# Expert weight chunks cast to bf16 in DRAM ahead of use, and slot rows transposed later

## The diff under test

Internal DRAM tensors hold 151 chunks (87 of the 128 gate/up chunks, all 64 down chunks) as bf16. GpSimd's queue fills them by DMAs from DRAM to DRAM, at most two in flight: 6 beside the key/value blocks, 8 beside each of 15 pairs, 3 beside the last pair, 6 beside the output projection, 16 beside the shared expert's gate/up chunks. The rounds read a cast chunk instead of the f32 one where there is one. The gather of a block of slot rows is issued behind the shared chunk and the cast, and its transposes come three chunks later (`XLATE`); the shared down stage gets four staging buffers in place of two. The diff, cut:

```diff
+XLATE = 3
+NU = 4
+CAST_PAIR = 8
+N_CAST = 6 + CAST_PAIR * (NPAIR - 1) + 3 + 6 + NC1
+
+N_CAST1 = N_CAST - NE * NC2
+CASTS = [(cc, ex) for cc in range(NC1) for ex in sorted((0, 4, 2, 6, 1, 5, 3, 7)[
+    :N_CAST1 * (cc + 1) // NC1 - N_CAST1 * cc // NC1])]
+CASTS += [(cc, ex) for cc in range(NC1, NC1 + NC2) for ex in range(NE)]
+CAST_AT = {c: k for k, c in enumerate(CASTS)}
...
+        self.d_cast = [dram(f"cast_dram{k}", [128, 4096], BF16) for k in range(N_CAST)]
...
-        self.stg = [at(f"stg{i}", [128, 1024], F32, W8 + 4 * KB * i) for i in range(2)]
+        self.stg = [at(f"stg{i}", [128, 1024], F32, R1 + 4 * KB * i) for i in range(NU)]
...
 def gp_program(e, m, S):
+    n_cast = 0
+    def cast():
+        nonlocal n_cast
+        cc, ex = CASTS[n_cast]
+        if n_cast >= 2:
+            e.wait_ge(S[f"cast{n_cast % 2}"], 16 * (n_cast // 2))
+        src = m.d_wgu[ex, cc] if cc < NC1 else m.d_wdn[ex, cc - NC1]
+        e.dma_start(out=m.d_cast[n_cast], in_=src).then_inc(S[f"cast{n_cast % 2}"], 16)
+        n_cast += 1
...
+        if 3 <= n < 9:
+            cast()
...
+        if pair >= 1:
+            for j in range(CAST_PAIR):
+                e.wait_ge(S["sc"], 48 * (pair - 1) + 40 // CAST_PAIR * j + 1)
+                cast()
...
+    for j in range(3):
+        e.wait_ge(S["sc"], 48 * (NPAIR - 1) + 8 * j + 1)
+        cast()
...
+    for i in range(6):
+        e.wait_ge(S["wm"], 4 * (i + 1))
+        cast()
...
+    rows(0)
     for k in range(NC1):
         e.wait_ge(S["rwc"], 2 * (k + 1))
         shared(8 + k)
+        cast()
+        if 1 <= k - XLATE + 1 < NSB:
+            rows(k - XLATE + 1)
...
+    e.wait_ge(S["cast0"], 16 * ((N_CAST + 1) // 2))
+    e.wait_ge(S["cast1"], 16 * (N_CAST // 2))
     for cc in range(NC1 + NC2):
         for ex in range(NE):
...
-            src = m.d_wgu[ex, cc] if cc < NC1 else m.d_wdn[ex, cc - NC1]
+            if (cc, ex) in CAST_AT:
+                src = m.d_cast[CAST_AT[cc, ex]]
+            else:
+                src = m.d_wgu[ex, cc] if cc < NC1 else m.d_wdn[ex, cc - NC1]
             e.dma_start(out=m.ring[ex], in_=src).then_inc(S[f"rg{ex}"], 16)
```

More of the change, by code:

```diff
@@ L30 @@
 NC2 = 8
+XLATE = 3
[6 more added lines that the diff above has]
+CASTS += [(cc, ex) for cc in range(NC1, NC1 + NC2) for ex in range(NE)]
+assert len(CASTS) == N_CAST
+CAST_AT = {c: k for k, c in enumerate(CASTS)}
 class Mem:
@@ L291, in gp_program, with rows @@
     e.wait_ge(S["xls1"], 64)
-    for k in range(NC1):
[L293 to L302, removed]
+    for j in range(3):
+        e.wait_ge(S[f"x1s{j}"], (48, 48, 32)[j])
+    def rows(b):
+        if b >= 1:
+            e.wait_ge(S["tt"], 16 + 2 * b)
+        e.indirect_dma_start(m.xrow, None, m.d_xln,
+                             bass.IndirectOffsetOnAxis(ap=m.slot_sb[:, 2 * b:2 * b + 1], axis=0)
+                             ).then_inc(S["xr"], 16)
+    rows(0)
+    for k in range(NC1):
         e.wait_ge(S["rwc"], 2 * (k + 1))
         shared(8 + k)
+        cast()
+        if 1 <= k - XLATE + 1 < NSB:
+            rows(k - XLATE + 1)
+    for b in range(NC1 - XLATE + 1, NSB):
+        rows(b)
+    e.wait_ge(S["cast0"], 16 * ((N_CAST + 1) // 2))
+    e.wait_ge(S["cast1"], 16 * (N_CAST // 2))
     for cc in range(NC1 + NC2):
@@ L386, in sp_program @@
         e.wait_ge(S[f"x1s{j}"], (48, 48, 32)[j])
-    e.wait_ge(S["xls0"], 64)
-    e.wait_ge(S["xls1"], 64)
-    e.wait_ge(S["tt"], 16)
+    e.wait_ge(S["rwc"], 2 * NC1)
     def half_in(u):
-        e.dma_start(out=m.stg[u % 2], in_=m.d_x1[:, u * 1024:(u + 1) * 1024]).then_inc(S[f"ul{u % 2}"], 16)
-    half_in(0)
-    half_in(1)
+        e.dma_start(out=m.stg[u % NU], in_=m.d_x1[:, u * 1024:(u + 1) * 1024]).then_inc(S[f"ul{u % NU}"], 16)
+    for u in range(NU):
+        half_in(u)
     for u in range(16):
         e.wait_ge(S["da"], 4 * (u + 1))
[L398 to L404, removed]
+        e.dma_start(out=m.d_res[:, u * 1024:(u + 1) * 1024], in_=m.stg[u % NU]).then_inc(S[f"us{u % NU}"], 16)
+        if u >= 1 and u + 3 < 16:
+            e.wait_ge(S[f"us{(u - 1) % NU}"], 16 * ((u - 1) // NU + 1))
+            half_in(u + 3)
+    for j in range(NU):
+        e.wait_ge(S[f"us{j}"], 64)
     e.wait_ge(S["bk"], NSB * NC1)
@@ L612, in pe_program, with turn_rows @@
     mm(m.ps_l[1][:, 0:64], m.ones_w, m.ohot, True, True).then_inc(S["rkp"], 1)
+    def turn_rows(b):
+        e.wait_ge(S["xr"], 16 * (b + 1))
+        turn(16 + 2 * b, m.xrow, 0)
+        turn(17 + 2 * b, m.xrow, 1)
     for k in range(NC1):
@@ L632, in pe_program @@
             t.then_inc(S["rwc"], 1)
[L633 to L637, removed]
+        if k >= XLATE:
+            turn_rows(k - XLATE)
     e.wait_ge(S["hh"], 2 * NC1)
@@ L650, in pe_program @@
             t.then_inc(S["dmm"], 1)
+        if NC1 + q - XLATE < NSB:
+            turn_rows(NC1 + q - XLATE)
     e.wait_ge(S["eb"], 1)
@@ L804, in act_program, with copy_rows @@
     xs3 = m.xsT.rearrange("p (c t) -> p c t", c=NDC)
+    def copy_rows(b):
+        e.wait_ge(S["tt"], 16 + 2 * b + 2)
+        e.copy(xs3[:, 8:16, b * 128:(b + 1) * 128], m.ps_t[1].rearrange("p (c t) -> p c t", c=8)
+               ).then_inc(S["xt1"], 1)
     for k in range(NC1):
@@ L811, in act_program @@
             e.activation(m.s1[th], m.ps_w[th], AF.Silu).then_inc(S["si"], 1)
[L812 to L816, removed]
+        if k >= XLATE:
+            copy_rows(k - XLATE)
+    for b in range(NC1 - XLATE, NSB):
+        copy_rows(b)
     score = m.slot_sb.bitcast(F32)
@@ L824, in copy_h @@
         e.wait_ge(S["tt2"], NSB * c + b0 + w // 128)
+        if g == 0:
+            for j in range(NU):
+                e.wait_ge(S[f"us{j}"], 64)
         e.copy(m.hT[:, c * NSL + b0 * 128: c * NSL + b0 * 128 + w], m.ps_t[g % 2][:, 0:w]).then_inc(S["hv"], 1)
@@ L830, in copy_h_after @@
             copy_h(4 * (n // NSB) + b // 4)
-    e.wait_ge(S["us0"], 128)
-    e.wait_ge(S["us1"], 128)
+    e.wait_ge(S["xls0"], 64)
+    e.wait_ge(S["xls1"], 64)
     for n in range(NSB * NC1):
@@ L1058, in dve_program, with copy_rows @@
     xs3 = m.xsT.rearrange("p (c t) -> p c t", c=NDC)
+    def copy_rows(b):
+        e.wait_ge(S["tt"], 16 + 2 * b + 1)
+        e.tensor_copy(xs3[:, 0:8, b * 128:(b + 1) * 128], m.ps_t[0].rearrange("p (c t) -> p c t", c=8)
+                      ).then_inc(S["xt0"], 1)
     for k in range(NC1):
@@ L1064, in dve_program @@
                             ALU.mult).then_inc(S["hh"], 1)
[L1065 to L1069, removed]
+        if k >= XLATE:
+            copy_rows(k - XLATE)
     for n in range(64):
         u = n // 4
-        r = m.stg[u % 2][:, (n % 4) * 256:(n % 4 + 1) * 256]
+        r = m.stg[u % NU][:, (n % 4) * 256:(n % 4 + 1) * 256]
         if n % 4 == 0:
-            e.wait_ge(S[f"ul{u % 2}"], 16 * (u // 2 + 1))
+            e.wait_ge(S[f"ul{u % NU}"], 16 * (u // NU + 1))
         e.wait_ge(S["dmm"], n + 1)
         e.tensor_tensor(r, m.ps_w[n % 4][:, 0:256], r, ALU.add).then_inc(S["da"], 1)
+        if n % 8 == 7 and NC1 + n // 8 - XLATE < NSB:
+            copy_rows(NC1 + n // 8 - XLATE)
     score = m.slot_sb.bitcast(F32)
-    e.wait_ge(S["us0"], 128)
-    e.wait_ge(S["us1"], 128)
+    e.wait_ge(S["xls0"], 64)
+    e.wait_ge(S["xls1"], 64)
     for n in range(NSB * NC1):
```

## The computation

```python
x = x + attn(layernorm(x), Wq, Wk, Wv, Wo)      # x (2, 4096, 2048), 32 heads of 64, 8 kv heads
h = layernorm(x)
logits = h @ router_w                            # 8 experts, all weights f32 2048 x 2048
score = sigmoid(max(logits)); e = argmax(logits)
he = silu((h*score) @ gate_w[e]) * ((h*score) @ up_w[e])
shared = silu(h @ shared_gate_w) * (h @ shared_up_w) @ shared_down_w
x = x + he @ down_w[e] + shared
```

## Where the time went without the edit

| | before |
|---|---|
| time, median of 3 (range) | 3124.65 us (3117.53 to 3157.9) |
| profiled execution | 3119.11 us, span of its slowest core 3117.6 us |
| spans of the 8 cores | 3067.7 to 3117.6 us |
| mean granted TensorE clock, core 7 | 0.864 of full speed |
| busy: PE, PEld, DVE, ACT, POOL | 77%, 42%, 30%, 31%, 7% |
| chain that ended last | PE 49%, DMA 35%, ACT 7% |
| DRAM traffic of a core | 581.20 MB read, 45.11 MB written |

### Profiler output for the unedited kernel

The page is one execution under the profiler, slowest core; times in us unless marked ns, Lnnn a source line. Parts: engine busy times, 40 slices in busy tenths (PEclk is TensorE's granted clock), DMA queues, the critical chain, the costliest instruction groups (busy, mean ns, idle before and its releaser), DMA issues.

```text
span 3117.6 us, 45058 instructions; the slowest of 8 cores (3067.7 to 3117.6 us)
## 1 busy us (share of the span) xinstructions
PE 2398.7 (77%) x14050; PEld 1318.4 (42%) x14050; DVE 926.7 (30%) x1564; ACT 971.4 (31%) x1385; POOL 223.9 (7%) x340
## 2 busy tenths in 40 slices
PE   2999799999999889599987676676676766566654
PEld 1444323333333234244676454454454544444443
DVE  5666646665666554211111000000010100000000
ACT  2333378888888842111101111111111110000000
POOL 0000000000000000111000000000010000121111
PEclk8999999999999989799999787678788777766676
DMA  9354400000200354855576988979899899999997
GB/s 144 51 72 62 48 15 14 15 8 15 41 15 8 55 143 162 135 107 111 129 178 139 151 137 146 157 133 160 148 154 158 142 159 166 192 206 191 193 195 178
DMA packets 108961, 360.77 MB, mean 116 GB/s; under 512 B 12240, under 2 KB 67152, under 8 KB 78288
## 3 DMA queue, kind: packets, MB, share of 16 engines
q0 software_dynamic: 60544, 284.75, 54.5%
q1 hardware_dynamic: 48208, 73.12, 7.6%
HBM read 581.20 MB, written 45.11 MB: 201 GB/s over the span
## 4 chain that ended last, share of the span: by engine, by line
PE 49%; DMA 35%; ACT 7%; issue 6%; DVE 2%; another core or an unknown queue 1%; POOL 0%; ACTq 0%; DVEq 0%; POOLq 0%; SPq 0%
DMA places<-wgu_l 18%; PE ps_w L674 14%; DMA places<-wdn_l 12%; PE ps_w L430 11%; ACT pslot L769 6%; PE ps_sc L430 5%; PE ps_ca L430 4%; PE ps_v L430 4%; PE ps_q L430 3%; PE ps_cb L430 3%; PE ps_k L430 2%; DMA res_dram<-stg 1%; PE ps_ssq L430 1%; PE ps_sum L430 1%; DMA stg<-x_dram 1%
## 5 line engine op out<-in xcount | busy, mean ns | idle before, releaser
L674 PE MATMUL ps_w<-places,xsT 128*128 x3840 | 592.1, 314 | 276.0 <-DMA places<-wgu_l 257.9
L769 ACT ACTIVATE pslot<-ps_sc,consts_sb 128x1024 bf16<-128x1024 f32 (+15 forms) x768 | 615.7, 854 | 92.4 <-PE ps_sc L430 77.4
L674 PEld LDWEIGHTS ps_w<-places,xsT 128*128 128x128 bf16 x3840 | 419.8, 110 | 429.1 <-issue 310.0
L674 PE MATMUL ps_w<-places,hT 128*128 x1920 | 328.4, 346 | 211.3 <-DMA places<-wdn_l 186.9
L839 ACT ACTIVATE sl<-ps_w,slot_sb 128x128 f32<-128x128 f32 x240 | 88.2, 368 | 905.6 <-PE ps_w L674 905.6
L674 PEld LDWEIGHTS ps_w<-places,hT 128*128 128x128 bf16 x1920 | 232.3, 121 | 307.2 <-issue 239.5
L1086 DVE SCALAR_TENSOR_TENSOR h<-ps_w,slot_sb,sl 128x128 bf16<-128x128 f32 x240 | 84.1, 350 | 805.0 <-ACT sl L839 805.0
L430 PE MATMUL ps_sc<-qslot,k_sb 64*128 64x512 bf16 (+15 forms) x1536 | 254.3, 325 | 33.2 <-ACT pslot L769 27.5
L430 PE MATMUL ps_ca<-pslot,v_sb 128*128 128x512 bf16 (+15 forms) x768 | 247.9, 326 | 26.6 <-DVE pslot L980 24.3
L430 PE MATMUL ps_cb<-pslot,v_sb 128*128 128x512 bf16 (+15 forms) x768 | 241.1, 318 | 0.0
L430 PE MATMUL ps_w<-xlnT,places 128*128 128x512 bf16 x1024 | 225.2, 381 | 0.0
(11 more groups left out here) (127 smaller groups left out, 1935.3 us busy)
## 6 DMA issues: line engine op xcount, KB each, us to landing
places<-wgu_l POOLq DMA_DIRECT2D x128, 1024.0 KB, 23.4
places<-wdn_l POOLq DMA_DIRECT2D x64, 1024.0 KB, 28.0
places<-sgu_l POOLq DMA_DIRECT2D x16, 1024.0 KB, 11.4
yc_dram<-yst SPq DMA_DIRECT2D x24, 640.0 KB, 37.4
xown<-xbt POOLq DMA_DIRECT2D x5, 2048.0 KB, 19.6
wqslab<-wq_l POOLq DMA_DIRECT2D x16, 512.0 KB, 6.1
wo_sb<-wo_l POOLq DMA_DIRECT2D x4, 2048.0 KB, 15.9
xt<-xtok SPq DMA_DIRECT2D x8, 1024.0 KB, 5.7
```

The source lines that it names most:

```text
L674: t = e.add_instruction(mybir.InstMatmult(name=e.bass.get_next_instruction_name(), ins=[w, x], outs=[out], start_tensor_calc=c == 0, stop_ ...
L769: e.activation(m.pslot[n_ex % NP].rearrange("p (h q) -> p h q", h=2)[:, :, lo:512], m.ps_sc[n_ex % 2].rearrange("p (h q) -> p h q", h=2)[: ...
```

## Timing with the edit

Change in run time: +5.8%.

The kernel after takes 3328.54 us (median of 4 runs, 3274.53 to 3341.57) against 3121.09 us before: the ratio is 1.058, with a 95% interval of 1.040 to 1.076. The profiled execution after took 3274.53 us, the span of its slowest core is 3273.0 us.

What follows compares the result with a forecast made beforehand. Transfers were taken to bound the experts' rounds, and the casts' DRAM bytes the attention pairs. The sum was 3125 - 430 + 565 = 3260 us, taken as 3240 since a stage may overlap better; range 2850 to 3340 us.

Steps and rivals of the forecast that it cites:

- slower: Whole kernel: slower than before by over 2%, chance 0.48.
- faster: Whole kernel: faster than before by over 2%, chance 0.40; within 2% had 0.12.
- The cast's price: Attention stage: DRAM bytes set the rate, 9.6 us a cast, 80 us a pair, +35 x 15 = +525 us.
- The opposite case: Attention stage: source bytes alone bind, 6.4 us a cast, 55 us a pair (+150 us), end near 2860 us; no separate chance.
- The gain in the rounds: Experts' rounds: halved source bytes shorten transfers, saving 16 x 16 + 8 x 22 = about 430 us.
- PE's 41 us a round: Gate/up rounds: transfers fall to 36 us, so PE's busy 41 us binds; 16 us gained in each of 16 rounds.
- A down round: Down rounds: from about 69 us to 42, say 46 with waits; 22 us gained in each of 8 rounds.
- The 6.8 us: Experts' rounds: time of one f32 chunk's transfer, expected to halve to 3.4 us with halved source bytes.
- some 40 us: First six casts and the 25 beside the output projection and shared expert: together add some 40 us.

## Review

### Why the prediction was right, and where its sum was off

**Main cause.** A cast in DRAM reads 2.1 MB and writes 1.05 MB, and all eight cores cast at the same time. Then each core gets about 326 GB/s for both together, so one cast costs 9.6 us (measured alone on eight cores; 4.95 us on one core). Eight of them beside a pair of heads, with the pair's query weights behind them on the same queue, make 79.3 us of a pair that took 45.0 us. The attention stage grows by 513 us, the two stages behind it by 112 us, and the experts' rounds give back 463 us. With four casts beside each pair the pair takes 45.9 us and the kernel 2935 us, 6.5% faster than before, where the change is 5.8% slower.

**The forecast of direction and size** was 3240 us as the likeliest, with 3260 us as the plain sum, and 3328.54 us was measured, inside the range of 2850 to 3340 us but 11 us under its upper end. The profiled execution was at 3274.53 us, the fastest of four. The forecast was close to undecided on the sign: "slower" had a chance of 0.48, "faster" 0.40, and the range held both outcomes. Term by term the sum was +525, +40 and -430 us, and the stages of the profiled execution give +513, +106 and -463: three misses of -12, +66 and -33 us, which in part cancel.

**The cast's price** was taken as 1.5 times the 6.4 us of an f32 chunk in a saturated burst, on the ground that DRAM bytes set the rate: 9.6 us, 80 us a pair, +525 us. Measured: 9.6 us, 79.3 us, +513 us. The ground was put to the test in three ways. With the casts of the first eight pairs landing in SBUF, so that only the DRAM write went, a pair took 56.6 us instead of 79 us. With only transfers on eight cores, reads, writes, casts and copies all ran at 325 to 342 GB/s of DRAM bytes a core. With the same transfers on one core, the cast ran at 636 GB/s of DRAM bytes (3.15 MB in 4.95 us). The Trainium skill, HBM Reference, Specifications, says that two cores share one memory domain, that a core streaming alone gets about 425 GB/s and each of two about 358 GB/s. This case's runs show 420 GB/s for the f32 load alone and 325 GB/s with all cores running, which agrees in kind and lies 9% under the page's shared figure.

**The opposite case** was that source bytes alone bind, with 55 us a pair and an end near 2860 us. The 79.3 us of a pair rule it out with all cores running. A core by itself would show it, and more: at 4.95 us a cast, eight casts and the query weights would need about 42 us, inside the 45 us of a pair (an estimate from the one-core run, with the query weights as half a cast). By the same working, a count of casts chosen from single-core rates comes out at eight, and from eight-core rates at four ((45 - 3.2) / 9.6, an estimate).

**The gain in the rounds** was forecast at 430 us and measured at 463 us. By parts, 16 gate/up rounds were to give 256 us and gave 249, and 8 down rounds were to give 176 us and gave 214. In the gate/up rounds the forecast let PE's 41 us a round bind over 36 us of transfers. They took 39.8 us, but not by that path: PE was granted a higher clock once it waited less and was busy for only 33 us a round, and it still waited 5 us a round for chunks. That the number came out near 41 is in part luck. A down round was put at 42 us of transfers and 4 of waits; it took 40.6 us with the DMA engines 98% busy, so there the path was right and the size 5 us too high. The 6.8 us that the forecast takes for an f32 chunk in the rounds stand in none of the rows beside it; 56.7 us over eight chunks are 7.1 us. These are windows inside the gate/up rounds before, then inside the gate/up and the down rounds after (columns: length, busy us and count of PE, PEld, DVE, ACT and POOL, granted clock, DMA share, GB/s):

```profile
1700.00:2500.00 800.00, 545.49 (x3605) 395.80 (x3604) 74.62 (x213) 103.98 (x270) 60.24 (x114) 0.79 0.88 149
```

```profile
2320.00:2900.00 580.00, 482.07 (x3684) 366.15 (x3683) 75.97 (x217) 105.21 (x274) 59.93 (x114) 0.94 0.83 211
2930.00:3240.00 310.00, 239.05 (x1816) 178.66 (x1814) 13.76 (x6) 41.51 (x113) 79.83 (x108) 0.96 0.98 314
```

The granted clock was 0.79 in the gate/up rounds before and 0.94 after, and 3684 matmuls take 482 us of PE instead of 545 us for 3605. The attention stage shows the reverse: 0.97 before and 0.75 after, where PE stood still for nearly half of each pair. That loss can have cost little, since the query weights came last and their queue was busy for 97.8% of the time.

**The term that was mis-sized most** is the smallest one, "some 40 us" for the first casts, those beside the output projection and those beside the shared expert. It measured 4 + 47 + 65 - 10 = 106 us. In the shared gate/up stage a chunk's load and a cast need 6.4 + 9.6 = 16 us, and PE needed 248 / 16 = 15.5 us a chunk with the casts left out, so by rates alone little should be lost; 332 us were taken, and 85 us of that go away with the casts. Most of it stands in PE's waits of that stage (us, times, longest):

```profile
PE ps_t L622 <- DMA xrow<-xln_dram,slot_sb: 84.8, 9, 49.1
```

Without the casts PE waited 11 us for these rows, and in the kernel before 29 us. The gathers of slot rows wait behind shared chunks and casts on GpSimd's queue, even three chunks apart: ahead of the one that PE awaited for 49.1 us the queue stood 33 us for two casts to land, and the gather itself took 32 us to land (6.8 us is the median before). Beside the output projection (+47 us) the casts share the engines with the token tiles that come in and go out: loads of a tile took 11.4 us to land instead of 5.7, stores 20.4 instead of 6.5. The forecast had priced no latency for neighbours on the queues. The change with four casts a pair keeps this term (the stages took 166 + 328 + 132 us against 147 + 267 + 139) and wins all the same.

**The restaging** had no term in the sum. Without casts, the later gathers and transposes and the four staging buffers made the kernel 1.1% faster (3081.68 against 3121.87 us), by 37 us in the two shared stages. The 106 us above are thus some 143 us of casts less these 37 us (an estimate).

### What to carry to other kernels

Idle DMA time in a stage is worth what the memory has left when all cores use it: price a DRAM to DRAM transfer by the bytes read plus the bytes written at the all-core rate of the same trace, and stop where the stage's idle time is filled. Work moved ahead on a queue that also feeds the critical path is nearly free up to that point and is paid in full beyond it. Here four casts a pair made the attention stage 12 us longer; the fifth to the eighth cost 33 us a pair, 8.4 us each, and saved 2.6 us each in the rounds (791 to 636 us for 60 more chunks). A rate taken from one core can be off by a factor of two for such transfers.

### What the runs showed of the hardware

- A cast from DRAM to DRAM of one chunk (2.1 MB read, 1.05 MB written) takes 9.6 us with eight cores and 4.95 us with one, a ratio of 1.94; a cast from DRAM to SBUF 6.45 and 4.99 us, a ratio of 1.29. The bf16 copy inside DRAM goes the same way, 6.43 and 3.30 us, a ratio of 1.95. Of the kinds tried, those that read and write DRAM in one transfer lose most when all cores run.
- On one core the DRAM write of a cast came free, that of a bf16 copy did not: 2.1 MB read and 1.05 MB written took as long as 2.1 MB read and nothing written (4.95 and 4.99 us). A bf16 copy of 1.05 MB inside DRAM took 3.30 us on one core, a bf16 load of it to SBUF 2.61 us. Cast and copy alike come to 636 GB/s, read plus written.
- Four in flight were no faster than two (9.60 and 9.59 us on eight cores, 4.95 us both on one), at 1 MB of bf16 each.
